# Pairwise-product tower: two middle passes of 384 rows, worked in TensorE tiles of 64 rows by 32 columns

### What does this kernel compute?

```python
# ids (1024, 32); tables of 1000 to 125000 rows x 64; all float32
e = stack([tbl_f[ids[:, f]] for f in range(32)], axis=1)         # 1024 x 32 x 64
rows, cols = triu_indices(32, k=1)                               # 496 pairs
pij = einsum('bpe,dpe,bpd->bp', e[:, rows], kernel, e[:, cols])  # kernel 64 x 496 x 64
z = pij @ W.T + b                                                # 1024 x 256
h = concatenate([z, dense_ctx], axis=1)                          # 1024 x 272
h = relu(h @ W_top1 + b_top1)                                    # 512
h = relu(h @ W_top2 + b_top2)                                    # 256
y = h @ W_top3                                                   # 1
```

### What does the change do?

The passes are 128, 384, 384 and 128 rows. In the two of 384 a macro is one step, and its products are made in tiles of 64 by 32 (`COLS`), eight matmuls instead of two; its sums are made right behind the products of the step three later, in four matmuls of 64 by 32 instead of two of 128 by 32. The sums of the two partition halves go to two banks of `acc`, and `acc` is copied away twice a pass instead of four times. The bank that held transposes goes to `acc`, and transposes take turns with the macros in the three product buffers. In a pass of 384 rows each block has three tiles of 128 rows; the blocks of the second pass are transposed one by one (48 transposes, before 32), and a block of the third pass is read back from DRAM right behind its own way out instead of behind the next block's. There are seven buffers `prod` instead of eight. The passes of 128 rows keep products of 64 by 128 and groups of four macros, with sums in 64 by 32.

```diff
-PASS_ROWS = (128, 256, 256, 256, 128)
+PASS_ROWS = (128, 384, 384, 128)
 NPASS = len(PASS_ROWS)
+EARLY = 2
 PASS_AT = [sum(PASS_ROWS[:p]) for p in range(NPASS)]
 
-XT_AT = (0, 128, 384, 0, 256)
-XT_AFTER = (None, None, None, 1, 1)
-XT_ROWS = 640
+XT_AT = (384, 0, 384, 0)
+XT_AFTER = (None, None, 0, 1)
+XT_ROWS = 768
...
-PRODS = 8
+PRODS = 7
+COLS = 32
+def product_cols(p):
+    return COLS if PASS_ROWS[p] > P else P
...
-Q_STEPS = 32
-GROUP = 4
+PART_STEPS = 64
 LAG = TBUFS
...
-def quarter_of(i):
+def group_size(p):
+    return 1 if product_cols(p) == COLS else 4
+def part_of(i):
     p, s, _ = MACROS[i]
-    return p, s // Q_STEPS
+    return p, s // PART_STEPS
 
 
 def groups():
     out = []
-    for _, members in itertools.groupby(range(NM), quarter_of):
+    for _, members in itertools.groupby(range(NM), part_of):
         members = list(members)
-        n = -(-len(members) // GROUP)
+        n = -(-len(members) // group_size(MACROS[members[0]][0]))
...
+SUMS_LEFT = [g for g, members in enumerate(GROUPS) if members[-1] + LAG >= NM]
...
 def pij_row(s, h, half):
-    quad = s // 2
-    return P * (quad // 16) + 32 * (2 * (s % 2) + h) + 2 * (quad % 16) + half
-FREE_ROW, FREE_ROWS = 28, DENSE // 4
-assert pij_row(NSTEPS - 1, 0, 1) % 32 == FREE_ROW - 1
+    return P * (2 * (s // PART_STEPS) + half) + COLS * (2 * (s % 2) + h) + s // 2 % COLS
+FREE_ROW, FREE_ROWS = 30, DENSE // 4
...
-EVENTS += [("x", (b, b + 1)) for b in range(SINGLES, TURNED, 2)]
+EVENTS += [("x", (b, b + 1)) for b in range(8, BLOCKS, 2)] + [("x", (b,)) for b in range(BLOCKS, TURNED)]
...
+USERS = [(kind, n) for i in range(NM) for kind, n in (
+    [("event", e) for e in EVENTS_BEFORE.get(i, ())] + [("macro", i)]
+    + [("event", e) for e in EVENTS_PRE.get(i, []) + EVENTS_POST.get(i, [])])]
+USE_OF = {user: n for n, user in enumerate(USERS)}
...
-        gathered = [sb(f"gathered{i}", [P, 2, P]) for i in range(GSLOTS)]
-        turned = sb("turned", [P, YSLOTS, 2, P])
+        gathered = [sb(f"gathered{i}", [P, TILES, P]) for i in range(GSLOTS)]
+        turned = sb("turned", [P, YSLOTS, TILES, P])
...
-        acc = ctx.enter_context(nc.psum_tensor("acc", [P, 512], F32))
-        tp = ctx.enter_context(nc.psum_tensor("tp", [P, 512], F32))
-        banks = [t_ps[:, (NM + i // 2) % TBUFS, i % 2, :] for i in range(2 * TBUFS)]
+        acc = ctx.enter_context(nc.psum_tensor("acc", [P, 2, 512], F32))
+        banks = [t_ps[:, (len(USERS) + i // 2) % TBUFS, i % 2, :] for i in range(2 * TBUFS)]
+        def buffer(kind, n):
+            return t_ps[:, USE_OF[kind, n] % TBUFS]
...
-                if b > TURNED:
-                    move_in(b - 1)
-                if (b - 1) % BLOCKS == BLOCKS - 1:
-                    load_dense((b - 1) // BLOCKS - 1)
+                behind = int(tiles_in(b) == 1)
+                if b - behind >= TURNED and tiles_in(b - behind) == tiles_in(b):
+                    move_in(b - behind)
+                if b % BLOCKS == 0 and b // BLOCKS >= 2:
+                    load_dense(b // BLOCKS - 2)
...
+            def wait_for_buffer(kind, n):
+                use = USE_OF[kind, n]
+                if use >= TBUFS:
+                    kind, n = USERS[use - TBUFS]
+                    pe.wait_ge(prod_ready if kind == "macro" else tp_stored, n + 1)
             def event(e):
                 kind, what = EVENTS[e]
                 for _ in range(WARM_UPS.get(e, 0)):
-                    pe.matmul(acc[:, 0:P], ident[:], ident[:], start=True, stop=True)
-                if e:
-                    pe.wait_ge(tp_stored, e)
+                    pe.matmul(acc[:, 0, 0:P], ident[:], ident[:], start=True, stop=True)
+                wait_for_buffer("event", e)
+                to = buffer("event", e)
...
+                wait_for_buffer("macro", i)
+                to = buffer("macro", i)
                 for s in range(k):
-                    for h in range(2):
-                        centre = STEPS[first + s][3 + h][0]
-                        mm = pe.matmul(t_ps[:, i % TBUFS, h, s * rows:(s + 1) * rows],
-                                       kres[64 * h:64 * h + 64, (first + s) * P:(first + s + 1) * P],
-                                       xt[64 * h:64 * h + 64, centre // 2, XT_AT[p]:XT_AT[p] + rows],
-                                       start=True, stop=True)
+                    for c in range(0, P, cols):
+                        for h in range(2):
+                            centre = STEPS[first + s][3 + h][0]
+                            at = (first + s) * P + c
+                            mm = pe.matmul(to[c:c + cols, h, s * rows:(s + 1) * rows],
+                                           kres[64 * h:64 * h + 64, at:at + cols],
+                                           xt[64 * h:64 * h + 64, centre // 2, XT_AT[p]:XT_AT[p] + rows],
+                                           start=True, stop=True)
                 mm.then_inc(t_ready, 1)
...
-                p, q = quarter_of(GROUPS[g][0])
+                p, part = part_of(GROUPS[g][0])
                 rows = PASS_ROWS[p]
-                if g and quarter_of(GROUPS[g - 1][0]) != (p, q):
-                    pe.wait_ge(pij_ready, p * QUARTERS + q)
+                if g and part_of(GROUPS[g - 1][0]) != (p, part):
+                    pe.wait_ge(pij_ready, p * QUARTERS + 2 * part)
                 pe.wait_ge(prod_ready, GROUPS[g][-1] + 1)
                 for i in GROUPS[g]:
                     _, first, k = MACROS[i]
                     for s in range(k):
-                        c = (first + s) // 2 % 16
+                        c = (first + s) // 2 % COLS
                         for h in range(2):
-                            col = 2 * ((first + s) % 2) + h
-                            mm = pe.matmul(acc[32 * col:32 * col + 32, 0:rows], sel[:, 30 - 2 * c:62 - 2 * c],
-                                           prod[:, i % PRODS, h, s * rows:(s + 1) * rows],
-                                           start=(c == 0), stop=(c == 15 or first + s >= NSTEPS - 2))
+                            col = COLS * (2 * ((first + s) % 2) + h)
+                            for half in range(2):
+                                side = slice(64 * half, 64 * half + 64)
+                                mm = pe.matmul(acc[col:col + COLS, half, 0:rows], sel[side, COLS - 1 - c:2 * COLS - 1 - c],
+                                               prod[side, i % PRODS, h, s * rows:(s + 1) * rows],
+                                               start=(c == 0), stop=(c == COLS - 1 or first + s >= NSTEPS - 2))
                 mm.then_inc(summed, 1)
...
-            sum_over_e(len(GROUPS) - 1)
+            for g in SUMS_LEFT:
+                sum_over_e(g)
...
-                copy(pij[:, q, PASS_AT[p]:PASS_AT[p] + PASS_ROWS[p]], acc[:, 0:PASS_ROWS[p]]).then_inc(pij_ready, 1)
+                copy(pij[:, 2 * part:2 * part + 2, PASS_AT[p]:PASS_AT[p] + PASS_ROWS[p]], acc[:, :, 0:PASS_ROWS[p]],
+                     ).then_inc(pij_ready, 2)
...
-    sel = np.zeros((P, 62), np.float32)
-    sel[0:64, 30] = 1.0
-    sel[64:128, 31] = 1.0
+    sel = np.zeros((P, 2 * COLS - 1), np.float32)
+    sel[:, COLS - 1] = 1.0
```

More of the change, by code:

```diff
@@ L94 @@
 GROUP_OF = {i: g for g, members in enumerate(GROUPS) for i in members}
-QUARTER_END = [g for g, members in enumerate(GROUPS)
-               if g + 1 == len(GROUPS) or quarter_of(members[0]) != quarter_of(GROUPS[g + 1][0])]
+PART_END = [g for g, members in enumerate(GROUPS)
+            if g + 1 == len(GROUPS) or part_of(members[0]) != part_of(GROUPS[g + 1][0])]
 SUMS_BEHIND = {members[-1] + LAG: g for g, members in enumerate(GROUPS) if members[-1] + LAG < NM}
-assert len(SUMS_BEHIND) == len(GROUPS) - 1
+SUMS_LEFT = [g for g, members in enumerate(GROUPS) if members[-1] + LAG >= NM]
+assert part_of(GROUPS[SUMS_LEFT[0]][0]) == part_of(NM - 1)
 assert max(map(len, GROUPS)) + LAG <= PRODS
 def pij_row(s, h, half):
-    quad = s // 2
-    return P * (quad // 16) + 32 * (2 * (s % 2) + h) + 2 * (quad % 16) + half
-FREE_ROW, FREE_ROWS = 28, DENSE // 4
-assert pij_row(NSTEPS - 1, 0, 1) % 32 == FREE_ROW - 1
+    return P * (2 * (s // PART_STEPS) + half) + COLS * (2 * (s % 2) + h) + s // 2 % COLS
+FREE_ROW, FREE_ROWS = 30, DENSE // 4
+assert pij_row(NSTEPS - 1, 0, 1) % 32 == FREE_ROW - 1 and 2 * (32 - FREE_ROW) == FREE_ROWS
 NB = NPASS * BLOCKS
 GSLOTS = 8
+TILES = max(PASS_ROWS) // P
 def tiles_in(b):
@@ L135 @@
 TURNED = 2 * BLOCKS
-SINGLES = 8
 EVENTS = [("w", 0), ("x", (0,)), ("w", 1), ("x", (1,)), ("x", (2,)), ("x", (3,)), ("x", (4,)), ("w", 2), ("x", (5,)),
           ("w", 3), ("x", (6,)), ("x", (7,))]
-EVENTS += [("x", (b, b + 1)) for b in range(SINGLES, TURNED, 2)]
+EVENTS += [("x", (b, b + 1)) for b in range(8, BLOCKS, 2)] + [("x", (b,)) for b in range(BLOCKS, TURNED)]
 EVENT_OF = {b: e for e, (kind, bs) in enumerate(EVENTS) if kind == "x" for b in bs}
@@ L172, in event_places @@
     for i in range(NM):
-        ahead = needs(min(i + 6, NM - 1))
+        p, _, k = MACROS[i]
```

(83 more changed lines are left out.)

### What did one profiled run look like?

How to read it: one execution, slowest core, us unless ns; L and a number is a source line. 1 busy time by engine, 2 the same in 40 slices (tenths; PEclk the granted TensorE clock), 3 DMA queues, 4 the chain that set the end, 5 groups by cost and what they waited for, 6 DMA issues and landing times.

```text
span 433.1 us, 11854 instructions
## 1 busy us (share of the span) xinstructions
PE 414.0 (96%) x5140; PEld 297.0 (69%) x5140; DVE 304.9 (70%) x319; ACT 82.7 (19%) x199; POOL 243.0 (56%) x260
## 2 busy tenths in 40 slices
PE   5579999989999999899999999999999999999997
PEld 3348999656777766677777667777776799965442
DVE  0127777777878898879889998889999888850000
ACT  1232305130030032112000603030005011201222
POOL 5777777777777777777777777777770000000000
PEclk9889999999999999999999999999999999999999
DMA  6897111111112333434334433344342100000000
GB/s 193 302 316 267 28 30 31 26 24 30 28 25 41 77 76 77 81 74 86 75 76 82 88 74 77 78 81 93 79 77 56 35 5 4 3 2 2 0 0 1
DMA packets 64246, 30.35 MB, mean 70 GB/s; under 512 B 50913, under 2 KB 57905, under 8 KB 64194
## 3 DMA queue, kind: packets, MB, share of 16 engines
q1 hardware_dynamic: 55458, 20.14, 18.4%
q0 software_dynamic: 8192, 8.40, 9.9%
q10 hardware_dynamic: 544, 1.05, 0.7%
HBM read 24.32 MB, written 5.25 MB: 68 GB/s over the span
## 4 chain that ended last, share of the span: by engine, by line
PE 90%; DMA 2%; POOL 2%; issue 2%; DVE 2%; ACT 1%; SPq 1%; ACTq 0%; DVEq 0%
PE t_ps L430 51%; PE acc L448 26%; PE t_ps L475 10%; POOL gathered L382 2%; PE tp L401 2%; DMA gathered<-tbl_dram,idx 1%; PE tp L406 1%; DVE prod L535 1%; SPq L335 1%; DMA idx<-ids_dram 1%; ACT xt L570 1%; DMA xt<-squares_dram 1%; PE t_ps L504 0%; DVE b_fold L544 0%; ACT w_eff L570 0%
## 5 line engine op out<-in xcount | busy, mean ns | idle before, releaser
L535 DVE TENSOR_TENSOR prod<-t_ps,xt 128x1024 f32<-128x1024 f32 (+1 forms) x248 | 272.1, 1144 | 73.9 <-PE t_ps L430 69.5
L382 POOL DMA_INDIRECT gathered<-tbl_dram,idx x256 | 242.8, 948 | 81.0 <-issue 76.5
L430 PE MATMUL t_ps<-xt,kres 64*128 64x256 f32 (+1 forms) x2480 | 237.3, 342 | 6.1 <-ACT xt L570 3.8
L430 PEld LDWEIGHTS t_ps<-xt,kres 64*128 64x128 f32 x2480 | 197.7, 188 | 45.4 <-issue 23.8
L448 PE MATMUL acc<-prod,sel 128*32 128x256 f32 (+1 forms) x2480 | 120.7, 339 | 0.0
L448 PEld LDWEIGHTS acc<-prod,sel 128*32 128x32 f32 x2480 | 69.6, 110 | 42.0 <-issue 8.7
L570 ACT ACTIVATE mixed<-xt 64x256 f32<-64x256 f32 (+2 forms) x140 | 55.4, 395 | 33.0 <-DMA xt<-squares_dram 26.0
L570 ACT ACTIVATE pij<-acc 128x256 f32<-128x256 f32 (+1 forms) x20 | 6.8, 341 | 200.9 <-PE acc L448 200.9
L475 PE MATMUL t_ps<-pij,w_eff 128*128 128x512 f32 x64 | 28.0, 595 | 0.0
L535 DVE TENSOR_TENSOR prod<-t_ps,mixed 128x1024 f32<-128x1024 f32 (+1 forms) x20 | 20.1, 1003 | 7.5 <-PE t_ps L430 4.0
L475 PEld LDWEIGHTS t_ps<-pij,w_eff 128*128 128x128 f32 x64 | 12.0, 190 | 14.7 <-issue 14.5
(11 more groups left out here) (13 smaller groups left out, 12.7 us busy)
## 6 DMA issues: line engine op xcount, KB each, us to landing
kres<-kres_dram SPq DMA_DIRECT2D x9, 768.0 KB, 6.2
gathered<-tbl_dram,idx POOLq DMA_INDIRECT x256
squares_dram<-turned SPq DMA_DIRECT2D x128, 32.0 KB
xt<-squares_dram SPq DMA_DIRECT2D x32, 128.0 KB
squares_dram<-turned SPq DMA_DIRECT2D x64, 16.0 KB
xt<-squares_dram SPq DMA_DIRECT2D x16, 64.0 KB
pij<-w_pair_dram ACTq DMA_DIRECT2D x1, 512.0 KB, 4.1
pij<-w_dram ACTq DMA_DIRECT2D x1, 512.0 KB, 5.2
```

The lines of the kernel that those rows point to most:

```text
L382: pool.indirect_dma_start(out=gathered[b % GSLOTS][:, t, DIM * half:DIM * (half + 1)], out_offset=None, in_=tables[f], in_offset=bass.Indi ...
L430: mm = pe.matmul(t_ps[:, i % TBUFS, h, s * rows:(s + 1) * rows], kres[64 * h:64 * h + 64, (first + s) * P:(first + s + 1) * P], xt[64 * h: ...
L535: last = nc.vector.tensor_tensor(to[:, :, s:s + at, :], t[:, :, s:s + at, :], factors(i, s, at), ALU.mult)
```

### What were the times without the change?

| | |
|---|---|
| median of three runs | 435.35 us (434.68 to 435.9) |
| the profiled execution's own time | 434.91 us |
| its span in the trace | 433.1 us |
| TensorE matmul busy | 414.0 us (96%), 5140 records |
| TensorE weight loads busy | 297.0 us (69%) |
| VectorE busy | 304.9 us (70%) |
| ScalarE busy | 82.7 us (19%) |
| GpSimd busy | 243.0 us (56%) |
| chain that ended last | PE 90%: products 51%, sums 26%, dense layers 10% |

### What happened to the run time?

The edit cost 5.4% of the run time.

The changed kernel takes 459.0 us (456.65 to 462.36, four runs) against 435.62 us (434.68 to 436.11, four runs) of the kernel before: 1.0545 times as long, 95% interval 1.0475 to 1.0616. The profiled execution took 462.36 us, the longest of the four; its span is 460.2 us.

The account below looks back on a forecast made before the run. The prediction took TensorE to bound the middle of the kernel: 435.4 us, less 12 for the streams, plus 3 for transposes and 3 for stalls, less 2 for fewer copies of `acc`, gave 427 us, range 412 to 447.

Parts of the forecast that it names:

- the gathers keep up: Second pass: gathers keep their pace of 1.25 us, so its 96 take 120 us, about the length of that pass.
- 3 us for stalls in the second pass: Second pass: its gathers take about as long as the pass, so some 3 us of stalls are added.
- strongest way to slower: Passes of 128 rows: eight sum records a step, not four; at 30.6 ns each up to 30 us more, about 452 us.
- likeliest sum: Whole kernel: 435.4 - 12 + 3 + 3 - 2 = 427 us, with no term for more sum records.
- 0.984 us: Passes of 384 rows: a step takes 0.656 us for products and half of that for sums, 244 us in all.
- 12 forecast: Middle passes: 248 steps of 384 rows take 244 us, 12 us less than 256 us for 372 steps.
- 3 for transposes: Second pass, TensorE: 16 more transposes at 0.2 us add 3 us.
- fewer copies of `acc`: Whole kernel: fewer copies of `acc` take 2 us off.
- 0.2 us each: TensorE's transposes: 0.2 us each, from 9.7 us for 48.
- 0.89 us for 768 elements: VectorE: products of 768 elements take about 0.89 us, under TensorE's 0.98, so it stays second, closely.

### Why was the prediction wrong?

It said 427 us (412 to 447) and faster; the kernel takes 459.0 us and is 5.4% slower.

**The main cause: VectorE's transposes of the third pass's blocks come too late in its program.** With nothing changed but their place, at least 10 macros (the program's units of work) ahead of the need instead of 5, the kernel took 441.9 us, 17.1 of the 24 us lost. A macro is now one step of 0.967 us, where it was two of 0.687, so a lead of 5 macros is 4.8 us, while a block (the rows of two fields) needs 7.7 us from the transpose to TensorE (237.57 to 245.30 us); in the kernel before, the shortest lead was 8 macros, 11 us. TensorE waits for the block, VectorE waits for TensorE, and the next transpose stands behind those products: each late block delays the next one. The last gathers of the late blocks were issued 14 to 26 us before their transposes. TensorE waited for four blocks, 11.2 us in all, and ran at half of its clock for 13.6 us around three of the waits; without the waits the granted clock stayed at 1.00. The failed step of the prediction is that it never priced this wait. It asked whether the gathers keep up (they do) and gave 3 us for stalls in the second pass; the third pass, whose blocks go over VectorE, SyncE and DRAM, had no term.

**The second cause: sums in twice as many small tiles in the passes of 128 rows.** With those sums in 128 by 32 tiles again and nothing else undone, the kernel took 453.6 us, 5.4 us less; undone beside the earlier transposes, they gave 5.2 us. The prediction named this only as its strongest way to slower and priced it at up to 30 us; its likeliest sum had zero. Neither was right. A record of 128 columns on a 64 by 32 tile costs 17.6 ns in the mean (34.9 us for 1,984), not the 30.6 ns of one on 128 by 32, so the count of records is no fixed price. In the traces the two passes of 128 rows were 9.6 us shorter with the wide sums; with the transposes put earlier, 4.6 us of the gain went again in the second pass, which began sooner but waited for the same gathers. The two causes undone together gave 436.7 us, 1.0051 times the kernel before: even then the change gained nothing.

**The gain on the plateau was there, and larger than forecast.** A step of 384 rows was put at 0.984 us and takes 0.967, so 248 steps are 240 us instead of 256 for the 372 before: 16 us gained against 12 forecast. Sums made step by step need the one tile shape: with products in 64 by 128 and sums in 64 by 32 a step takes 1.63 us and the kernel 590.5 us. That the gain over the kernel before, which made its sums in groups, comes from the shape and not from the 384 rows is only argued: eight of its steps take 5.52 us, 0.27 us over the dense layers' rate, and change shape twice.

**Where the gain went once the holes were filled.** With the earlier transposes the passes between take 264.6 us against 266.3 before: 16 us gained on the streams, 2 kept. So about 25 us (264.6 - 240) are not plateau, against 10 before (266.3 - 256). The windows of the second and the third pass with the earlier transposes (us, busy time and records of PE, PEld, DVE, ACT and POOL, granted clock, DMA share, GB/s):

```profile
80.05:218.67 138.62, 133.79 (x3120) 70.83 (x3126) 117.74 (x133) 27.21 (x50) 104.73 (x112) 1.00 0.23 42
218.68:344.90 126.22, 124.28 (x2985) 77.53 (x2969) 118.76 (x153) 15.69 (x30) 79.26 (x84) 1.00 0.39 76
```

At 0.967 us a step each would be 119.9 us. The second pass is 18.7 us longer, where that of the kernel before was 93.1 us, 8 us over its 124 steps of 0.687. That is 11 us more, for which the prediction had 6: 3 for transposes and 3 for stalls. The 2 us that it took off for fewer copies of `acc` did not come: by the profile TensorE never waited for these copies in the kernel before, and in the changed kernel it did four times, 1.7 us. By the traces, what lies between the 427 us forecast and the 441.9 measured with the earlier transposes is about 10 us in the two passes of 128 rows, 5 in the second pass, 3 in the third and the 2 of the copies, less 4 that the streams gained beyond the forecast. So 441.9 us lies inside the range forecast, but still on the slower side of the kernel before.

Part of the second pass's excess is its transposes on TensorE. The prediction took 0.2 us each. The timeline of TensorE in the changed kernel has, from 126.22 to 137.80 us, eleven steps (176 records of products) and one event of three transposes. Rows are start, length and instruction; the pattern of two steps begins with the sixteen records:

```profile
126.22 1.05 PE L470 MATMUL t_ps<-xt,kres 64*32 64x384 f32 x16
...
132.14 0.55 PE L439 MATMUL t_ps<-ident,gathered 128*128 128x128 f32 x3
...
137.80 0.85 PE L470 MATMUL t_ps<-xt,kres 64*32 64x384 f32 x16
```

Eleven steps are 10.64 us; they took 11.58. An event thus costs 0.94 us, 0.31 us a transpose; three at 0.2 us and two changes of tile shape at an estimated 0.16 us would be 0.92, so the break of the one shape by tiles of 128 by 128 can explain it, but no run tested that. Thirteen such events lie in the second pass, an estimated 12 us in all. What the other 12 to 13 us are made of (waits up to 120 us, the last 35 us of the third pass, where SyncE issues the last pass's 64 ways out and VectorE's transposes wait for them, copies of `acc`) was read from the traces only and not taken apart by a run.

**VectorE was read rightly.** It was put at 0.89 us for 768 elements; five take 4.53 us in a row, 0.91 each. TensorE bounded the plateau, but closely: with the earlier transposes VectorE was busy for 19.65 of the 20 us from 240 to 260 us.

### What carries over to other kernels?

A lead counted in loop iterations shrinks when the iterations get shorter: after a change of tile or pass size, compare every prefetch lead in microseconds with the time of the whole way, engine and queues included. Work that feeds a transfer and stands in the program of an engine that itself waits for the result of such transfers turns one late block into a series of late ones; put it as early as its input allows, and do not trust a plan's own times: here the plan ran 7 to 11 us ahead of the chip. And keep one tile shape through a loop that alternates two kinds of small matmuls, but take account of short streams, where smaller tiles only add records.

### What did the runs show of the hardware?

- Alternating 64 by 128 and 64 by 32 tiles every step takes away the overlap of the two: 1.63 us against 0.967 us a step. By an estimate from the dense layers' rate, 0.32 us of it goes to the two changes of shape.
- Eight tiles of 64 by 32, products and sums mixed, stream 24 records of 384 columns in 0.967 us, 40 ns a record, at full granted clock; 128 columns take 17.6 ns of busy time a record (34.9 us for 1,984), where on tiles of 128 by 32 they take 30.6 ns. The Trainium skill, page TensorEngine Tiling (Array Packing), section Instruction Overhead, states about 60 cycles of overhead for each matmul; at 2.4 GHz that would be an estimated 25 ns. A matmul here is two records, 35 ns of busy time, so no run here shows whether that overhead adds up across tiles.
- TensorE waited for four blocks, for 2.3, 1.9, 4.7 and 2.3 us. About 1 us after the first and the fourth, and 1 us before the end of the third, the granted clock fell to its lower level, 1.2 of 2.4 GHz, for 3.4, 3.4 and 6.8 us; with the second it stayed at 2.4 GHz. With VectorE's transposes put earlier, and so without these waits, it stayed there through all passes of 384 rows.
